# A four-block convolution kernel: block 0's image strips stored once, with two rows interleaved by pixel

## The diff under test

HI and LO of a strip become one array each instead of three shifted copies. The strip's ten rows lie in six steps of 2 x 66 elements: step i holds rows i and i+4, interleaved pixel by pixel, with a pad pixel at either end. A tap is then an offset of `(t + dy) * 132 + 2 * dx` into it, and a tile holds rows t and t+4 in place of t and t+2, its pixels alternating between the two rows. The writes of HI and LO have a stride of two elements and become one instruction per strip in place of three; fewer border memsets are needed. The order of the pixels is carried through: the copy of `para` out of PSUM into PO is done in two halves that interleave the pixels, the moves of the sums into SUMS read with a stride, the final transposes write with one, and the end of the last strip is taken as six rows (0 to 2, 4 to 6) in one instruction, then two (3 and 7), in place of 4, 2 and 2 rows.

```diff
-PLANE = (CR + 2) // 2 * W
+PAIRS = 6
+STEP = 2 * PW
-        HI = sb("HI", [P, 2, 3, 2, PLANE], F32R)[0]
-        LO = sb("LO", [P, 2, 3, 2, PLANE], F32R)[0]
+        HI = sb("HI", [P, 2, PAIRS * STEP], F32R)[0]
+        LO = sb("LO", [P, 2, PAIRS * STEP], F32R)[0]
-        def strip_rows(s, dx):
-
-            c0 = max(dx - 1, 0)
-            c1 = W + min(dx - 1, 0)
-            a = s * CR * W
-            return UB[:, a:a + 2 * PLANE].rearrange("p (r t c) -> p t r c", t=2, c=W)[:, :, :, c0:c1]
...
+        def strip_rows(s):
+
+            at = UB[:, s * CR * W:(s * CR + 1) * W]
+            return bass.AP(tensor=at.tensor, offset=at.offset, ap=[at.ap[0], [4 * W, 2], [W, PAIRS], [1, W]])
+
+        def strip_copy(m, s):
+
+            return m[:, s % 2, :].rearrange("p (i c k) -> p k i c", c=PW, k=2)[:, :, :, 1:1 + W]
 
         def strip_pixels(m, b, g, tap):
 
-            t = g % STRIP_T
-            r = t // 2 * 4 + t % 2 + tap // 3
-            return m[32 * b:32 * b + 32, g // STRIP_T % 2, tap % 3, r % 2, r // 2 * W:r // 2 * W + P]
-
-        def last_rows(ap, r, m):
-
-            return ap.rearrange("p (r c) -> p r c", c=W)[:, r:r + (m if m > 2 else 3):1 if m > 2 else 2, :]
+            a = (g % STRIP_T + tap // 3) * STEP + 2 * (tap % 3)
+            return m[32 * b:32 * b + 32, g // STRIP_T % 2, a:a + P]
+
+        def last_rows(ap, n):
+
+            a, m = (0, 3) if n == 0 else (3, 1)
+            return ap.rearrange("p (k c) -> p k c", k=2)[:, :, a * W:(a + m) * W]
+
+        def para_pixels(j, half):
+
+            a = j * CH + half * 2 * P
+            return PO[:, a:a + 2 * P].rearrange("p (t c k) -> p k t c", t=2, k=2)
+
+        def para_bank(j, half):
+
+            return ps[j][:, half * 2 * P:(half + 1) * 2 * P].rearrange("p (k t c) -> p k t c", k=2, c=W)
...
-                for dx in range(3):
-                    gp.wait_ge(hi_done, 3 * s + dx + 1)
-                    gp.tensor_tensor(strip_copy(LO, s, dx), strip_rows(s, dx), strip_copy(HI, s, dx).bitcast(F32), ALU.subtract).then_inc(lo_done, 1)
+                gp.wait_ge(hi_done, s + 1)
+                gp.tensor_tensor(strip_copy(LO, s), strip_rows(s), strip_copy(HI, s).bitcast(F32), ALU.subtract).then_inc(lo_done, 1)
...
-                for dx in range(3):
-                    act.activation(strip_copy(HI, s, dx), strip_rows(s, dx), ACT.Copy).then_inc(hi_done, 1)
+                act.activation(strip_copy(HI, s), strip_rows(s), ACT.Copy).then_inc(hi_done, 1)
...
-                act.activation(PO[:, j * CH:(j + 1) * CH], ps[j][:, :], ACT.Identity, bias=PAR[:, CB:CB + 1]).then_inc(para_by_scalar, 1)
+                for half in range(2):
+                    act.activation(para_pixels(j, half), para_bank(j, half), ACT.Identity, bias=PAR[:, CB:CB + 1]).then_inc(para_by_scalar, 1)
...
-                        to = SUMS[k % 2][32 * b:32 * b + 32, :].rearrange("p (h d r c) -> p h d r c", h=2, d=2, r=2)[:, :, i // 2, :, i % 2 * 32:i % 2 * 32 + 32]
-                        ins = act.activation(to, TURN[k % 2][32 * i:32 * i + 32, :, b, :].rearrange("p (h r) c -> p h r c", h=2), ACT.Copy)
+                        to = SUMS[k % 2][32 * b:32 * b + 32, :].rearrange("p (k t c) -> p t k c", k=2, c=W)[:, :, :, 16 * i:16 * i + 16]
+                        ins = act.activation(to, TURN[k % 2][32 * i:32 * i + 32, :, b, :].rearrange("p t (c k) -> p t k c", k=2), ACT.Copy)
...
-                pe.transpose(sums_bank(0 if last else 1).rearrange("p (r c) -> p r c", c=W)[:, r:r + 3:2, :], RED[:, g % RING, :], ID[:, :]).then_inc(sums_transposed, 1)
+                pe.transpose(sums_bank(0 if last else 1).rearrange("p (k t c) -> p t c k", k=2, c=W)[:, g % STRIP_T, :, :], RED[:, g % RING, :], ID[:, :]).then_inc(sums_transposed, 1)
...
-                ve.tensor_scalar(PO[:, j * CH:(j + 1) * CH], ps[j][:, :], PAR[:, CB:CB + 1], None, ALU.add).then_inc(para_by_vector, 1)
+                for half in range(2):
+                    ve.tensor_scalar(para_pixels(j, half), para_bank(j, half), PAR[:, CB:CB + 1], None, ALU.add).then_inc(para_by_vector, 1)
...
-            ve.wait_ge(last_added, 2)
-            for i, (r, m) in enumerate(((0, 4), (4, 2))):
-                ve.bn_stats(ST[:, k + i, :], last_rows(last, r, m)).then_inc(stats1_done, 1)
+            ve.wait_ge(last_added, 1)
+            ve.bn_stats(ST[:, k, :], last_rows(last, 0)).then_inc(stats1_done, 1)
             ve.wait_ge(sums_transposed, STRIP_T)
-            xs = last_rows(last, 5, 2)
-            ve.tensor_tensor(xs, last_rows(sums_bank(0), 5, 2), xs, ALU.add).then_inc(x1_done, 1)
+            xs = last_rows(last, 1)
+            ve.tensor_tensor(xs, last_rows(sums_bank(0), 1), xs, ALU.add).then_inc(x1_done, 1)
```

More of the change, by code:

```diff
@@ L76 @@
 Z_DIAG = 2
-Z_BORDER = Z_DIAG + 1 + 2 + 2 * 2 * 2 + 1
+Z_BORDER = Z_DIAG + 1 + 2 + 2 * 2 + 1
 Z_WEIGHT = Z_BORDER
@@ L120, in build @@
         PAR = sb("PAR", [P, NPAR])[0]
-        ST = sb("ST", [P, NCH + 2, 6])[0]
+        ST = sb("ST", [P, NCH + 1, 6])[0]
         MV = sb("MV", [P, 2])[0]
@@ L387, in copy_bank @@
             return ps[COPY_BANKS[4 * i + b]]
-        def strip_rows(s, dx):
-            c0 = max(dx - 1, 0)
-            c1 = W + min(dx - 1, 0)
-            a = s * CR * W
-            return UB[:, a:a + 2 * PLANE].rearrange("p (r t c) -> p t r c", t=2, c=W)[:, :, :, c0:c1]
[L396 to L400, removed]
-        def strip_pixels(m, b, g, tap):
-            t = g % STRIP_T
-            r = t // 2 * 4 + t % 2 + tap // 3
-            return m[32 * b:32 * b + 32, g // STRIP_T % 2, tap % 3, r % 2, r // 2 * W:r // 2 * W + P]
-        def last_rows(ap, r, m):
-            return ap.rearrange("p (r c) -> p r c", c=W)[:, r:r + (m if m > 2 else 3):1 if m > 2 else 2, :]
+        def strip_rows(s):
[3 more added lines that the diff above has]
+            return m[:, s % 2, :].rearrange("p (i c k) -> p k i c", c=PW, k=2)[:, :, :, 1:1 + W]
+        def strip_pixels(m, b, g, tap):
+            a = (g % STRIP_T + tap // 3) * STEP + 2 * (tap % 3)
[8 more added lines that the diff above has]
+            return ps[j][:, half * 2 * P:(half + 1) * 2 * P].rearrange("p (k t c) -> p k t c", k=2, c=W)
         def load_x(queue, k):
@@ L446, in _ @@
                     load_stack(sp, b, k, k + 1, raw_in[k])
-            sp.wait_ge(lo_done, 3 * NCH)
+            sp.wait_ge(lo_done, NCH)
             load_stack(sp, 1, 0, EARLY, raw_in_u)
@@ L494, in _ @@
             for m in (HI, LO):
[L495 to L498, removed]
+                for c in (0, STEP - 2):
+                    edge = m[:, :, :].rearrange("p a (i n) -> p (a i) n", n=STEP)[:, :, c:c + 2]
+                    gp.memset(edge.bitcast(F32), 0.0).then_inc(zeroed, 1)
             gp.memset(MHALF[:, :], -0.5).then_inc(zeroed, 1)
@@ L636, in _ @@
             k = NCH - 1
-            for r, m in ((0, 4), (4, 2)):
-                xs, ls = last_rows(X[:, k * CH:(k + 1) * CH], r, m), last_rows(LAST[:, :], r, m)
-                gp.tensor_tensor(xs, xs, ls, ALU.add).then_inc(last_added, 1)
+            xs = last_rows(X[:, k * CH:(k + 1) * CH], 0)
+            gp.tensor_tensor(xs, xs, last_rows(LAST[:, :], 0), ALU.add).then_inc(last_added, 1)
             gp.wait_ge(var_ready, 2)
@@ L777, in _ @@
             act.wait_ge(sums_transposed, STRIP_T - 1)
-            for r, m in ((0, 4), (4, 2)):
-                ins = act.activation(last_rows(LAST[:, :], r, m), last_rows(sums_bank(1), r, m), ACT.Copy)
-            ins.then_inc(last_copied, 1)
+            act.activation(last_rows(LAST[:, :], 0), last_rows(sums_bank(1), 0), ACT.Copy).then_inc(last_copied, 1)
             act.wait_ge(raw_in[0], 16 * 12)
@@ L868, in product_tap @@
                     if i == 0:
-                        pe.wait_ge(hi_done, 3 * (g // STRIP_T + 1))
+                        pe.wait_ge(hi_done, g // STRIP_T + 1)
                     elif i == TAPS:
-                        pe.wait_ge(lo_done, 3 * (g // STRIP_T + 1))
+                        pe.wait_ge(lo_done, g // STRIP_T + 1)
                 if n == 0 and tap % 3 == 0:
@@ L883, in back @@
             def back(g, last=False):
-                t = g % STRIP_T
-                r = t // 2 * 4 + t % 2
-                pe.transpose(sums_bank(0 if last else 1).rearrange("p (r c) -> p r c", c=W)[:, r:r + 3:2, :], RED[:, g % RING, :], ID[:, :]).then_inc(sums_transposed, 1)
+                pe.transpose(sums_bank(0 if last else 1).rearrange("p (k t c) -> p t c k", k=2, c=W)[:, g % STRIP_T, :, :], RED[:, g % RING, :], ID[:, :]).then_inc(sums_transposed, 1)
             def block0(first, end):
@@ L938, in _ @@
                 if j % 2 == 0:
-                    pe.wait_ge(para_by_scalar, j // 2 + 1)
+                    pe.wait_ge(para_by_scalar, j + 2)
                 else:
-                    pe.wait_ge(para_by_vector, j // 2 + 1)
+                    pe.wait_ge(para_by_vector, j + 1)
                 for u in range(4):
@@ L1206, in _ @@
             last = X[:, k * CH:(k + 1) * CH]
```

(15 more changed lines are left out.)

## The computation

```python
def _gn(v): ...                       # each channel of each image: minus mean, over sqrt(var + 1e-5)

def _L0_conv_ref(x, W, pw, pb, cw, cb):
    para = relu(conv2d(x, pw, pb, 0))                 # 1x1, 32 -> 16
    para = conv2d(para, cw, cb, 1).reshape(B, 16, P)  # 3x3, 16 -> 16
    xu = patches(x, 3, 3, pad=1)                      # (B, 1, 32 * 9, P)
    t = einsum('goje,bgjp->bgoep', W, xu)             # 32 outputs x 16 sets, at each pixel
    return einsum('bgoep,bep->bgop', t, para)

x = x + _L0_conv_ref(_gn(x), ...)
```

## Where the time went without the edit

| what | before |
|---|---|
| time, median of 3 runs (lowest to highest) | 366.17 us (365.05 to 366.42) |
| span of the profiled execution, first to last instruction (its own time stands nowhere but among the three above) | 365.7 us |
| mean granted TensorE clock, share of full speed | 0.986 |
| busy share: TensorE matmul / weight load / VectorE / ScalarE / GpSimd | 95 / 77 / 67 / 27 / 37 % |
| share of the chain that ended last: TensorE, all lines | 87 % |
| of it, block 0's matmuls (line 878) | 54 % |
| of it, VectorE | 7 % |

### Its profile

How to read it: one execution, slowest core, us unless ns; L and a number is a source line. 1 busy time by engine, 2 the same in 40 slices (tenths; PEclk the granted TensorE clock), 3 DMA queues, 4 the chain that set the end, 5 groups by cost and what they waited for, 6 DMA issues and landing times.

```text
span 365.7 us, 13097 instructions
## 1 busy us (share of the span) xinstructions
PE 347.1 (95%) x5860; PEld 283.0 (77%) x5860; DVE 244.3 (67%) x376; ACT 97.3 (27%) x225; POOL 134.3 (37%) x276
## 2 busy tenths in 40 slices
PE   4999999999999999999999999799999899899994
PEld 3568899999999999999999999333486622567572
DVE  4675878888879788888797889443431557902262
ACT  1552003424125025131250050100051259432200
POOL 3537767849888060050430010426020066400001
PEclk9999999999999999999999999999999989899998
DMA  7913000001102103012024804340000000032023
GB/s 238 236 25 98 3 3 2 4 2 43 47 4 53 38 8 83 2 39 53 3 66 99 186 9 102 79 127 3 0 2 4 1 2 0 0 72 56 4 88 147
DMA packets 11689, 18.55 MB, mean 51 GB/s; under 512 B 3761, under 2 KB 4273, under 8 KB 11505
## 3 DMA queue, kind: packets, MB, share of 16 engines
q1 hardware_dynamic: 11056, 16.66, 18.0%
q10 hardware_dynamic: 576, 1.05, 0.8%
HBM read 6.13 MB, written 2.10 MB: 23 GB/s over the span
## 4 chain that ended last, share of the span: by engine, by line
PE 87%; DVE 7%; DMA 2%; issue 1%; ACT 1%; POOL 1%; POOLq 0%; SPq 0%; DVEq 0%; ACTq 0%
PE ps L878 54%; PE ps L985 8%; PE ps L1082 5%; PE ps L1107 5%; PE ps L950 3%; PE ps L1026 3%; PE ps L1050 3%; DMA X<-in_x 2%; PE ps L932 2%; PE ps L1066 2%; PE ps L1016 1%; DVE UB L1136 1%; DVE S L1324 1%; DVE PROD L1170 1%; PE ps L944 1%
## 5 line engine op out<-in xcount | busy, mean ns | idle before, releaser
L878 PE MATMUL ps<-WHI,HI 32*128 32x512 f32 x1152 | 147.5, 385 | 0.5 <-DVE PQ L1140 0.5
L878 PE MATMUL ps<-WHI,LO 32*128 32x512 f32 x1152 | 147.5, 385 | 0.0
L878 PE MATMUL ps<-WLO,HI 32*128 32x512 f32 x1152 | 146.8, 384 | 0.0
L878 PEld LDWEIGHTS ps<-WHI,HI 32*128 32x128 f32 x1152 | 131.3, 183 | 1.2 <-DVE PQ L1140 0.6
L878 PEld LDWEIGHTS ps<-WHI,LO 32*128 32x128 f32 x1152 | 130.9, 183 | 1.4 <-issue 1.0
L878 PEld LDWEIGHTS ps<-WLO,HI 32*128 32x128 f32 x1152 | 131.2, 183 | 0.6
L1170 DVE TENSOR_TENSOR PROD<-ps,PT 128x512 f32<-128x512 f32 x128 | 85.2, 683 | 28.2 <-PE ps L878 28.2
L1178 DVE TENSOR_REDUCE RED<-PROD 128x64 f32<-128x1024 f32 x64 | 78.1, 1220 | 2.2
L529 POOL TENSOR_TENSOR LO<-UB,HI 128x630 fp32r<-128x630 f32 (+1 forms) x24 | 34.8, 1481 | 63.3 <-ACT HI L733 55.2
L769 ACT ACTIVATE SUMS<-TURN 32x128 f32<-32x128 f32 x112 | 34.5, 308 | 53.0 <-DVE TURN L1186 51.7
L733 ACT ACTIVATE HI<-UB 128x630 fp32r<-128x630 f32 (+1 forms) x24 | 15.8, 723 | 92.5 <-PE ps L878 83.9
(11 more groups left out here) (239 smaller groups left out, 318.7 us busy)
## 6 DMA issues: line engine op xcount, KB each, us to landing
SK<-X SPq DMA_DIRECT2D x104, 64.0 KB, 2.0
RA<-in_w SPq DMA_DIRECT2D x12, 192.0 KB, 5.2
out_x<-OT SPq DMA_DIRECT2D x8, 256.0 KB, 2.1
SK<-X SPq DMA_DIRECT2D x4, 384.0 KB, 6.0
YQ<-IMG SPq DMA_DIRECT2D x16, 66.0 KB, 2.5
X<-in_x ACTq DMA_DIRECT2D x4, 256.0 KB, 5.9
X<-in_x SPq DMA_DIRECT2D x4, 256.0 KB, 5.6
W2A<-in_w2a SPq DMA_DIRECT2D x4, 144.0 KB, 2.3
```

Of the source, the lines that this page charges most:

```text
L878: ins = pe.matmul(product_bank(n), strip_pixels(m, b, g, tap), wt[32 * b:32 * b + 32, tap, :], start=(i == 0), stop=(i == PROD_TAPS - 1))
```

## Measured

Run time went up by 1.5%.

The changed kernel is slower: 372.81 us (median of 6 runs, 369.18 to 374.03) against 366.49 us (6 runs, 365.05 to 369.46) of the kernel before, a ratio of 1.0149 (95% interval 1.0109 to 1.0188), 4.0 to 6.9 us.

What follows compares the result with a forecast made beforehand. TensorE was taken to set the pace, with block 0's matmuls unchanged. At most 0.2 us from the first strip and 0.1 us at the end summed to -0.3 us: 365.9 us, 8 times in 10 between 364.5 and 367.6.

Steps and rivals of the forecast that it cites:

- the steady stretch doesn't move: Block 0's matmuls from 31.5 us on: same count, columns and order, only the stationary pixels' start address new; no time change.
- A load of 183 ns in a turn of 242 ns leaves room for 59 ns: Pixel loads in block 0's matmuls: with four row groups, a slower load has 59 ns of room in each turn.
- the slower side: Whole kernel: the outcome of being slower by over 0.5%, given a chance of 0.15.
- The strongest way to slower: Pixel loads starting 8 or 16 bytes off whole rows load more slowly; 2 ns on each of 3456 matmuls gives 373 us.
- The removed work of ScalarE and GpSimd lies beside the path: High parts 15.8 to 8 us, low parts 34.8 to 15 us; both engines mostly wait, so the steady stretch gains nothing.
- The first low part, done sooner: First strip: its low part comes some 2.5 us sooner while TensorE starts the early matmuls; gain 0.2 us at most.
- The para copies in halves stay hidden: Before the transposes: two more instruction starts on each engine, hidden behind the matmuls ahead of them.
- The end of the strip gains 0.1 us: At the end, two statistics instructions of 0.61 us together become one of about 0.55 us: 0.1 us.

## Looking back

### Why the prediction was wrong

The main cause: the change moved the starts of the pixel loads, and of the weights that stream past them, to other remainders modulo 256 bytes, and where these remainders differ TensorE goes on more slowly. A turn, in which each of the four row groups does one load and one matmul, went from 226.7 to 232.1 ns, and block 0's matmuls from first to last start from 207.8 to 212.4 us: 4.5 of the measured 4.0 to 6.9 us. Two runs show it from both sides. The changed kernel with its row step padded to 192 elements and the column offsets left out, so that all starts and weights are equal modulo 256 as before, took 226.7 ns a turn and 366.35 us, ratio 0.9998 (0.9958 to 1.0037). The old kernel with 128 unused bytes put ahead of its weights, and no pixel load changed, took 232.4 ns and 372.48 us, ratio 1.0169 (1.0089 to 1.0249).

The change does both things at once: rows of 528 bytes spread the starts of the loads, and the smaller HI and LO put the weights 128 bytes off HI modulo 256. Either alone costs about as much as both: with the row step padded to 144 elements, which makes the weights equal to HI again but leaves the starts apart, a turn took 231.7 ns.

Step by step:

- *The matmuls are left alone, only the start address of their pixels changes, so the steady stretch doesn't move.* This step failed. It took a new start address for free, and it left out that the weights' addresses change too, as the arrays ahead of them shrink. The count, order and columns did stay, and the 4.5 us sit in this stretch.
- *A load of 183 ns in a turn of 242 ns leaves room for 59 ns.* This failed too, and with it the reason for giving the slower side a chance of 0.15. The 242 ns was the average of a first stretch in which the four images are moved apart, so that from about 40 to 43 us not every row group takes part, and its 570 matmuls were short of the 588 that start there; the steady turn was 226.7 ns. Nor is the room a cushion: the load rows still read 183 ns after the change, and the turn grew by 5.5 ns all the same.
- *The strongest way to slower: pixels that start 8 or 16 bytes off load more slowly, 2 ns a matmul, 373 us.* The size was near, 1.37 ns a matmul; that the time came out at 372.81 us is in part luck, as 1.37 ns make 4.7 us of the 6.3 us between the medians. The reason was only partly right. Starts off by 8 and 16 bytes alone, in the old kernel, cost 2.2 ns a turn. Starts at multiples of 64 bytes in the changed kernel still cost 4.6 ns. And the old loads, untouched, lost 5.7 ns once the weights moved. So it is where loads and streaming weights lie against each other, not a load's own start alone.
- *The removed work of ScalarE and GpSimd lies beside the path.* Right: 8 and 15 us were estimated, 7.6 and 15.1 us measured, and it bought nothing.
- *The first low part, done sooner, gives 0.2 us at most.* It gave none: against the first matmul the low part ended 2.5 us earlier, but the early matmuls took 2.93 against 2.94 us.
- *The para copies in halves stay hidden.* Right: the transposes began right behind the matmuls ahead of them and took 1.90 us in both.
- *The end of the strip gains 0.1 us.* The statistics went from 0.61 to 0.55 us as estimated. From the last reduction to block 1 it was 5.73 us before and 5.70 after, so 0.03 us at most.

The Trainium skill, in "TensorE: Matmul & The Clock Gate", section "Step-by-step: what each phase is for", says that TensorE has two independent SBUF read ports and that loading the next tile's weights "doesn't steal SBUF read bandwidth from the running matmul". By that the turn would not depend on where the two operands lie. The run with the weights moved by 128 bytes disagrees: 232.4 against 226.7 ns, with the same loads and the same streams. The measurement decides.

What stays open: how much each remainder costs, and what in the chip makes unequal remainders slow. With the weights moved by 128 bytes all loads still started at one remainder, so loads at different remainders are not needed for the loss; whether they also disturb one another was not tried apart from this.

### What to carry to other kernels

Where TensorE loads a new stationary operand for every matmul and never idles, as here, the addresses of both operands are part of the design: lay rows, halves and arrays out so that loads and streams start at equal remainders modulo 256 bytes, and after any change of an array's size look where the arrays behind it have moved. Compare the starts of the matmuls, here every fourth one, rather than the matmuls' busy share or the load's own duration: both looked the same here while the stretch lost 2%. Padding the row step to a multiple of 256 bytes brought the changed kernel, with all taps computed, from 372.81 to 368.6 us, which can't be told from the kernel before (ratio 1.0044, 0.9993 to 1.0095).

### What the runs showed of the hardware

- Operands equal modulo 256 bytes gave a turn of 226 or 227 ns every time for four loads of 32 x 128 and four matmuls of 32 x 512 (float32r). With unequal ones the turn scatters, 228.9 to 232.4 ns on average.
- Moving pixels and weights together by 32 bytes changed nothing: 226.7 ns.
- Pixel starts off by 8 and 16 bytes gave the same 228.9 ns in two quite different layouts, the old one and the changed one with a step of 192 elements.
- The weight load's row kept its 182 or 183 ns in every run. The matmul's median went from 384 to 388 or 389 ns where the turn was above 231 ns, and stayed at 384 ns at 228.9 ns, where the scatter shows only in its maximum (412 and 419 ns for the third product, against 393 ns) and in the starts. The Trainium skill, in "Perfetto Trace Analysis", section "Per-engine timelines", says that the profiler estimates a matmul's end. That fits these rows: the starts are the evidence.
